# Node work between two edge stages, done in four chunks of 512 nodes, three of them inside the first edge stage

### What does this kernel compute?

```python
xn = layernorm(x)
update = segment_sum(edge_message(xn[src], edge_attr_128) * edge_weight, dst)   # first edge stage, 64 channels
out0 = bn(relu(bn(update)) @ w2 + b2)
x = x + out0 + mixing0(xn)              # mixing over all nodes: k/v norm, kv sums, gelu MLP
x = x + layernorm(x) @ weight.T + bias  # feed-forward
xn = layernorm(x)
up = xn @ W_up                          # 256 channels, gathered by src in the second edge stage
msg = segment_sum(edge_product(up[src], edge_attr_4, edge_attr_16), dst)        # second edge stage
x = x + norm(poly(msg)) + mixing1(xn)
x = x + gated_ffn(layernorm(x))
```

### What was edited?

Node work is cut into four chunks of 512 nodes. A chunk is a function of 22 steps `s`, each on one engine. Three chunks start at half-steps `CHAT` (186, 210 and 234; two half-steps to a step) of the first edge stage, after the mixing set, whose tiles now come each three steps and whose last products each two. The start of a chunk waits until the edge tiles `DONE` (144, 272, 400) have been added to `vacc`; a new flag from the data adds a pass if an edge tile of a chunk comes later than that. The column form of the three chunks is kept in a table `xnd` in HBM and read back after the stage; the fourth chunk runs after the stage. `MO` now holds the residual, `acc1` takes the place of `XT`, and `bu` is loaded at the start.

```diff
-AAT = MIX0 + 4 * NT + 6
+MPER = 3
+AAT = MIX0 + MPER * NT + 5
 H1AT = [AAT + 4 + 2 * i for i in range(8)]
-MOAT = [H1AT[-1] + 2 + 3 * i for i in range(8)]
+MOAT = [H1AT[-1] + 2 + 2 * i for i in range(8)]
+QN = 512
+CQ = NT // 4 - 1
+CHAT = [2 * MOAT[-1] + 4 + 24 * c for c in range(CQ)]
+DONE = [(c + 1) * QN * ET // N + 16 for c in range(CQ)]
...
-        U = arena[:, 18432:18432 + NPAD]
+        RC = arena[:, 16384:17408]
+        YC = arena[:, 17408:18432]
+        XC = arena[:, 26752:27776].rearrange("p (k n) -> p k n", k=2)
         gkv = r0.take(512)
         bkvr = r0.take(512)[0:1, :]
         bkv = r0.take(512)
...
 
+            def keep(g, c):
+
+                sp.wait_ge(S["s_cole"], 4 * g + 4)
+                sp.dma_start(xnd[:, c * 2 * QN:(c + 1) * 2 * QN], RC).then_inc(S["s_xnd"], 16)
+
+            def store_up(g, c):
+
+                sp.wait_ge(S["s_upr"], 2 * g + 2)
+                sp.dma_start(utab[QN * c:QN * c + QN, :].rearrange("(t p) h -> p t h", p=P),
+                             YC.rearrange("p (t d) -> p t d", d=D)).then_inc(S["s_utab"], 16)
+
...
+                for n in range(QT + 12):
+                    if n < QT:
+                        sp.wait_ge(S["s_e"], j * QT + max(n - 3, -1) + 2)
+                        sp.dma_start(EA[:, n % 3, :], A["eaT"][:, n * 512:(n + 1) * 512]).then_inc(eal[n % 3], 16)
+                    for c in range(CQ):
+                        if n == CHAT[c] // 2 + 18:
+                            keep(j * CQ + c, c)
+                            store_up(j * CQ + c, c)
+                sp.wait_ge(S["s_xnd"], (j + 1) * (16 * CQ))
+                sp.sem_inc(S["s_step"], 1)
...
-            sp.wait_ge(S["s_ue"], 4)
+            sp.wait_ge(S["s_u"], npass * CQ + 1)
+            sp.sem_inc(S["s_step"], 1)
+            sp.wait_ge(S["s_xnd"], npass * (16 * CQ))
+            sp.sem_inc(S["s_step"], 1)
+            for c in range(CQ):
+                sp.dma_start(YT[:, :, QN * c:QN * c + QN],
+                             xnd[:, c * 2 * QN:(c + 1) * 2 * QN].rearrange("p (k n) -> p k n", k=2)
+                             ).then_inc(S["s_yt"], 16)
...
-            sp.dma_start(shv.rearrange("p t k -> p (t k)"), A["sh"]).then_inc(S["s_utab"], 16)
-            for c in range(4):
-                sp.wait_ge(S["s_upr"], 2 * c + 2)
-                sp.dma_start(utab[512 * c:512 * c + 512, :].rearrange("(t p) h -> p t h", p=P),
-                             UPR[:, 4 * c:4 * c + 4, :]).then_inc(S["s_utab"], 16)
-            sp.wait_ge(S["s_utab"], UT)
+            sp.dma_start(shv.rearrange("p t k -> p (t k)"), A["sh"]).then_inc(S["s_yt"], 16)
+            store_up(npass * CQ, CQ)
+            sp.wait_ge(S["s_utab"], npass * (16 * CQ) + 16)
+            sp.sem_inc(S["s_step"], 1)
+            sp.wait_ge(S["s_yt"], UT)
...
+            def chunk(g, c, s):
+
+                if s == 1:
+                    act.wait_ge(S["s_u"], g + 1)
+                    act.activation(UC[0:H, :], ps[0:H, 6, :], ACT.Relu, bias=bnb[0:H, 3:4],
+                                   scale=bns[0:H, 3:4]).then_inc(S["s_ue"], 1)
+                if s in (5, 14):
+                    for i in range(2):
+                        act.wait_ge(S["s_row"], 4 * g + 2 * (s // 14) + i + 1)
+                        if s == 5 and i == 0 and c:
+                            act.wait_ge(S["s_xnd"], g * 16)
+                        act.activation(RC[:, i * QN:(i + 1) * QN], ps[:, 6 + i, :], ACT.Copy).then_inc(S["s_rowe"], 1)
+                if s in (7, 16):
+                    act.wait_ge(S["s_var"], 2 * g + s // 9 + 1)
+                    act.activation(std[:, 4 * c:4 * c + 4], var[:, 4 * c:4 * c + 4], ACT.Sqrt).then_inc(S["s_std"], 1)
+                if s in (10, 19):
+                    for k in range(2):
+                        act.wait_ge(S["s_col"], 4 * g + 2 * (s // 19) + k + 1)
+                        if s == 10:
+                            o = XC[:, k, :]
+                        elif c < CQ:
+                            o = RC[:, k * QN:(k + 1) * QN]
+                        else:
+                            o = YT[:, k, QN * c:QN * c + QN]
+                        act.activation(o, ps[:, 6 + k, :], ACT.Copy).then_inc(S["s_cole"], 1)
+                if s == 21:
+                    for i in range(2):
+                        act.wait_ge(S["s_up"], 2 * g + i + 1)
+                        act.activation(YC[:, i * QN:(i + 1) * QN], ps[:, 6 + i, :], ACT.Copy).then_inc(S["s_upr"], 1)
+
...
             with act.Fori(0, npass) as j:
                 for n in range(-3, QT + 7):
                     mix(j, n)
+                    chunks(j, 2 * n)
                     if n + 3 < QT:
...
                         edges(j, n + 2)
+                    chunks(j, 2 * n + 1)
...
                         outer(j, n)
-
-            for c in range(4):
-                act.wait_ge(S["s_u"], c + 1)
-                act.activation(U[half_of(c), NCH * c:NCH * (c + 1)], ps[half_of(c), c, 0:NCH], ACT.Relu,
-                               bias=bnb[half_of(c), 3:4], scale=bns[half_of(c), 3:4]).then_inc(S["s_ue"], 1)
-            rows_and_std(1)
-            cols_out(1)
-            rows_and_std(2)
-            cols_out(2)
-            for i in range(NT // 2):
-                act.wait_ge(S["s_up"], i + 1)
-                act.activation(UPR[:, 2 * i:2 * i + 2, :].rearrange("p t d -> p (t d)"), ps[:, 4 + i % 4, :],
-                               ACT.Copy).then_inc(S["s_upr"], 1)
+                act.wait_ge(S["s_xnd"], (j + 1) * (16 * CQ))
+
+            for s in range(22):
+                chunk(npass * CQ, CQ, s)
...
-                t, k = divmod(n - MIX0, 4)
+                t, k = divmod(n - MIX0, MPER)
                 if 0 <= t < NT and k == 0:
...
+            def chunk(g, c, s):
+
+                if s == 0:
+                    w = min(QN, NW - QN * c)
+                    if c:
+                        pe.wait_ge(S["s_upr"], g * 2)
+                    pe.matmul(ps[0:H, 6, 0:w], idd, vacc[:, QN * c:QN * c + w], start=True, stop=True).then_inc(S["s_u"], 1)
+                if s == 2:
+                    pe.wait_ge(S["s_ue"], g + 1)
+                    for o in range(2):
+                        pe.matmul(ps[:, 7 - o, :], w2g[0:H, o * P:(o + 1) * P], UC[0:H, :], start=True,
+                                  stop=True).then_inc(S["s_lw"], 1)
+                if s in (4, 13):
+                    if s == 4:
+                        pe.wait_ge(S["s_res"], 2 * g + 2)
+                    else:
+                        pe.wait_ge(S["s_ffr"], 2 * g + 2)
+                    for i in range(2):
+                        for t in range(2):
+                            for k in range(2):
+                                m = 4 * c + 2 * i + t
+                                tr = pe.transpose(ps[:, 6 + i, t * D + k * P:t * D + (k + 1) * P],
+                                                  MO[:, k, m * P:(m + 1) * P], ident)
+                        tr.then_inc(S["s_row"], 1)
+                if s in (9, 18):
+                    for k in range(2):
+                        for t in range(4):
+                            pe.wait_ge(S["s_ln"], 8 * g + 4 * (s // 18) + t + 1)
+                            tr = pe.transpose(ps[:, 6 + k, t * P:(t + 1) * P], YC[:, t * D + k * P:t * D + (k + 1) * P],
+                                              ident)
+                        tr.then_inc(S["s_col"], 1)
+                if s == 11:
+                    pe.wait_ge(S["s_cole"], 4 * g + 2)
+                    for o in range(2):
+                        for k in range(2):
+                            mm = pe.matmul(ps[:, 6 + o, :], wfT[:, k, o * P:(o + 1) * P], XC[:, k, :],
+                                           start=(k == 0), stop=(k == 1))
+                        mm.then_inc(S["s_ff"], 1)
+                if s == 20:
+                    pe.wait_ge(S["s_cole"], 4 * g + 4)
+                    for i in range(2):
+                        for t in range(2):
+                            for k in range(2):
+                                m = 2 * i + t
+                                if c < CQ:
+                                    x = RC[:, k * QN + m * P:k * QN + (m + 1) * P]
+                                else:
+                                    x = YT[:, k, QN * c + m * P:QN * c + (m + 1) * P]
+                                mm = pe.matmul(ps[:, 6 + i, t * D + k * P:t * D + (k + 1) * P], x, bu[:, k, :],
+                                               start=True, stop=True)
+                        mm.then_inc(S["s_up"], 1)
+
+            def chunks(j, h):
+
...
+                for c in range(CQ):
+                    if h == CHAT[c]:
+                        pe.wait_ge(S["s_rmw"], (j * NB) * 20 + DONE[c] + 1)
+                        pe.wait_ge(S["s_moe"], (j + 1) * 8)
+                    chunk(j * CQ + c, c, h - CHAT[c])
+
             with pe.Fori(0, npass) as j:
                 for n in range(-3, QT + 5):
...
```

(182 more changed lines are left out.)

4 lines of the change are left out of this document (removed).

### What did one profiled run look like?

How to read it: one execution, slowest core, us unless ns; L and a number is a source line. 1 busy time by engine, 2 the same in 40 slices (tenths; PEclk the granted TensorE clock), 3 DMA queues, 4 the chain that set the end, 5 groups by cost and what they waited for, 6 DMA issues and landing times.

```text
span 1592.4 us, 39588 instructions
## 1 busy us (share of the span) xinstructions
PE 1287.9 (81%) x13341; PEld 756.7 (48%) x13341; DVE 937.6 (59%) x2511; ACT 577.8 (36%) x1852; POOL 957.2 (60%) x1004
## 2 busy tenths in 40 slices
PE   3588788787787778657688999889888888885999
PEld 2355455455554445435344444444444454433567
DVE  5545555555433444346366676777677776768873
ACT  3233233333333333223344345445445432232520
POOL 0677777777777777700467777777777777730000
PEclk9679889898889888788699899999999999987999
DMA  6423333333333333230433333334333433420001
GB/s 220 113 67 86 74 80 80 80 81 80 81 80 81 81 81 80 48 106 38 123 105 110 112 104 114 111 111 113 111 111 108 114 112 112 114 82 1 0 14 39
DMA packets 78907, 141.72 MB, mean 89 GB/s; under 512 B 25434, under 2 KB 34170, under 8 KB 78200
## 3 DMA queue, kind: packets, MB, share of 16 engines
q0 software_dynamic: 40000, 81.98, 19.7%
q1 hardware_dynamic: 38712, 57.24, 11.9%
HBM read 134.46 MB, written 4.67 MB: 87 GB/s over the span
## 4 chain that ended last, share of the span: by engine, by line
PE 37%; POOL 20%; issue 17%; DVE 14%; DMA 5%; ACT 4%; DVEq 2%; SPq 0%; POOLq 0%; PEldq 0%; ACTq 0%
POOL ring L423 18%; PE ps L967 5%; PE ps L953 5%; DVE arena L1388 5%; PE ps L940 5%; PE ps L1120 3%; DMA ring<-mtab,src 3%; PE ps L1111 3%; PE ps L783 2%; POOL arena L432 2%; DVE arena L1386 2%; PE ps L989 2%; ACT wfT L594 2%; PE ps L796 1%; PE ps L976 1%
## 5 line engine op out<-in xcount | busy, mean ns | idle before, releaser
L432 POOL DMA_INDIRECT arena<-utab,src x500 | 475.8, 952 | 258.0 <-issue 146.7
L423 POOL DMA_INDIRECT ring<-mtab,src x500 | 481.2, 962 | 196.6 <-issue 189.0
L1250 DVE TENSOR_TENSOR arena<-ps,ring 128x1024 f32<-128x1024 f32 x125 | 153.1, 1224 | 284.5 <-PE ps L783 271.9
L1388 DVE TENSOR_TENSOR arena<-ps,arena 128x768 f32<-128x768 f32 x250 | 226.5, 948 | 0.0
L582 ACT ACTIVATE arena<-ps 128x512 f32<-128x512 f32 x195 | 117.5, 602 | 274.5 <-PE ps L940 262.4
L953 PE MATMUL ps<-arena 64*128 64x256 f32 x1008 | 150.3, 418 | 70.7 <-DVE arena L1388 69.4
L967 PE MATMUL ps<-arena 128*8 128x128 f32 (+1 forms) x4000 | 174.2, 319 | 0.0
L783 PE MATMUL ps<-arena,ring 128*64 128x128 f32 x2000 | 161.4, 312 | 0.0
L953 PEld LDWEIGHTS ps<-arena 64*128 64x128 f32 x1008 | 91.4, 194 | 142.2 <-issue 104.8
L774 PE MATMUL ps<-ring 128*32 128x97 f32 x1000 | 50.3, 275 | 128.4 <-DMA ring<-mtab,src 126.4
L940 PE MATMUL ps<-arena 64*64 64x256 f32 (+1 forms) x1560 | 141.7, 436 | 13.2 <-DMA arena<-in_rbf 8.4
(11 more groups left out here) (229 smaller groups left out, 1778.7 us busy)
## 6 DMA issues: line engine op xcount, KB each, us to landing
arena<-in_eaT SPq DMA_DIRECT2D x125, 256.0 KB
ring<-mtab,src POOLq DMA_INDIRECT x500
arena<-utab,src POOLq DMA_INDIRECT x500
arena<-in_rbf SPq DMA_DIRECT2D x132, 32.0 KB
ring<-in_fw SPq DMA_DIRECT2D x2, 1024.0 KB, 5.5
utab<-arena SPq DMA_DIRECT2D x4, 512.0 KB, 4.0
XT<-in_xT SPq DMA_DIRECT2D x2, 1000.0 KB
out<-XT SPq DMA_DIRECT2D x15, 128.0 KB, 1.7
```

What stands on the lines that cost most here:

```text
L423: pool.indirect_dma_start(MR[:, n % 4, k, 0:H], None, mtab, bass.IndirectOffsetOnAxis(ap=src[:, 4 * n + k:4 * n + k + 1], axis=0)).then_in ...
L432: pool.indirect_dma_start(G1[:, n % NSLOT, k, :], None, utab, bass.IndirectOffsetOnAxis(ap=src[:, 4 * n + k:4 * n + k + 1], axis=0)).then_ ...
L1250: dve.tensor_tensor(RM[:, n % 2, :, :, :], ps[:, 1, 0:P].rearrange("p (t q) -> p t q", t=4).unsqueeze(3).broadcast_to([P, 4, KH, WIN]), SW ...
L1388: return dve.tensor_tensor(q[:, :, 3 * part - 2:3 * part + 1, :], tp[:, :, part + 1:part + 2, :].broadcast_to([P, 4, 3, H]), x[:, :, 1:4, ...
```

### What were the times without the change?

| what | value |
|---|---|
| time, median of 3 runs | 1590.6 us (1589.48 to 1592.89) |
| span of the profiled execution | 1592.4 us |
| PE busy | 1287.9 us (81%) |
| DVE busy | 937.6 us (59%) |
| ACT busy | 577.8 us (36%) |
| POOL busy | 957.2 us (60%) |
| first edge stage, gathers | 45.0 to 677.3 us (start of the first and the last) |
| second edge stage, gathers | 768.3 to 1411.1 us |

### What was expected?

The prediction took GpSimd's gathers to bound the first edge stage and a serial chain of node work to bound the gap after it. Its sum was 1590.6 - 30 + 8 = 1568.6 us, rounded to 1568, range 1556 to 1582.

### Did it help?

Faster: a run takes 1.6% less time than it did.

The changed kernel takes 1564.03 us (1563.63 to 1568.55, 4 runs) against 1590.04 us before (1588.52 to 1592.89, 4 runs). The ratio is 0.984, with a 95% interval of 0.9826 to 0.9854: 26.0 us less. Predicted were 1568 us, with a range of 1556 to 1582.

A forecast was written before the change was run, and what follows sets the result against it.

The forecast's parts named there:

- GpSimd sets the pace of the first stage, and the other engines have room: In the first edge stage: gathers of 0.945 us each set the pace; TensorE waits 126.4 us in all for rows.
- A chunk behind the stage is a chain of 22 steps with nothing to overlap: Between the stages: one chunk alone takes 36 us plus the store's 3.73 us, so the gap is 30 us shorter.
- The third chunk's last steps delay the end of the stage by 5 us: In the first stage's drain: VectorE's final additions stand behind the chunk's statistics and normalisation, costing an estimated 5 us.
- The steps with a chunk slow the stage by 3 us: In steps 93 to 125: a chunk adds about 1 us of TensorE work per step; 3 us allowed.
- The sum, 1568 us: Whole kernel: 1590.6 us less 30 us for the gap plus 8 us given back, 1568.6 us, rounded to 1568.
- The way to a slower time: In the first stage: TensorE's in-order waits add 1 us to each of 32 steps, ending near 1600 us; slower 0.05.

### Why was the prediction right, and which of its terms were mis-sized?

The kernel became 26.0 us faster (1590.04 to 1564.03 us, ratio 0.984, 0.9826 to 0.9854) because three of four chunks of node work now run in the first edge stage, in time that TensorE, VectorE and ScalarE had free while GpSimd's gathers set the pace. The gap between the stages shrank from 69.7 us to 36.4 us, and 7.4 us were lost again in the drain of the first stage, the time from its last gather to its last addition.

- **GpSimd sets the pace of the first stage, and the other engines have room.** Right. The last gather starts at 677.2 us with the chunks and at 677.3 us without. With only the mixing set moved closer in the old kernel, the time was 1590.55 us (ratio 0.9993, 0.9983 to 1.0002), and its last gather started at 677.3 us too.
- **A chunk behind the stage is a chain of 22 steps with nothing to overlap; the gap becomes about 40 us (36 and the store's 3.73).** The mechanism was right and the size a little too high: 36.4 us, of which the store takes 2.93 us and the chain 33.5 us, 1.5 us a step where 1.6 us was assumed (22 of which are 35.2 us, rounded up to 36). With two chunks behind the stage the gap was 69.8 us and the time 1590.44 us, that of the kernel before (ratio 0.9992, 0.9977 to 1.0007). So the gain is one of place: a chunk inside cost nothing until the drain, a chunk behind cost 33.4 us.
- **The third chunk's last steps delay the end of the stage by 5 us, since VectorE's additions stand behind its statistics and normalisation.** The place was right, the size was 7.4 us (697.7 to 705.1 us), and the reason holds for a part only. The additions come in blocks of 20, and by the starts and ends of the last two blocks 3.2 us passed on VectorE: the chunk's statistics until 685.54 us stood ahead of the last block but one, and its normalisation among that block's additions. What the step left out is the other 4.2 us, in which VectorE's additions stood behind copies that came late: in TensorE's order the chunk's products stand ahead of the stage's contractions. Its last transposes and its last product (687.81 and 690.28 us) ran ahead of the last contraction, whose final matmul started at 696.0 us in place of 685.6 us, and VectorE waited 1.92 us for the copy of it before the last 20 additions. The two are tied together, as the transposes waited for VectorE's normalised rows, and no run separates them. With the third chunk ending six steps earlier the additions ended at 697.5 us and the kernel took 1557.71 us; with two steps earlier, at 700.9 us and 1560.61 us. The two times stand in the order of their drains, though their ranges of runs overlap; that the place and not the amount of work makes the delay rests on the ends of the additions.
- **The steps with a chunk slow the stage by 3 us.** This term was mis-sized: no slowing is seen. The first gather started at 45.2 us and the last at 677.2 us, against 45.0 and 677.3 us, although TensorE was busy 34.22 us of 40 in the middle of the chunks.
- **The sum, 1568 us.** It adds up to 22 us saved (1568.6 us, rounded down); measured were 26.0 us. The gap saved 33.3 us and not 30, the stage lost nothing and not 3, and the drain lost 7.4 us and not 5.
- **The way to a slower time, that in-order waits on TensorE starve the gathers.** The waits exist, but they cost time only in the drain: the last gather starts when it did before.

One thing stays open. In the profiled executions the second stage's gathers take 642.8 us before (768.3 to 1411.1) and 638.0 us after (742.5 to 1380.5), which makes the two spans differ by 30.6 us where the medians differ by 26.0 us. The span before, 1592.4 us, lies above those of the 19 runs of this kernel that were recorded beside the experiments (1588.2 to 1592.2 us). The change also puts the second stage's accumulator elsewhere in memory. The profiled executions of the four kernels with the new place show 635.9 to 638.9 us for these gathers, the two with the old place 641.4 and 642.8 us; yet the kernel with two chunks behind the stage has the new place, shows 638.9 us and took 1590.44 us as a whole, as before. So whether a part of the 4.8 us belongs to the change is not shown.

### What carries over to other kernels?

Serial work between two stages can cost next to nothing when it is cut into pieces that start as soon as their part of the data is final and are put into a stage whose pace another engine sets; the wait of the busiest engine for that pace (here 126.4 us on gathered rows) is a first measure of the room. Let the last such piece end before the stage drains: in the drain the pace is no longer set by the slow engine, and the piece's work and waits stand in front of the stage's own last work on every engine that both use (7.4 us here; with the piece ending six steps earlier the additions ended where they did before, and the kernel took 6.3 us less). A piece that must run alone costs its full chain of handovers, 33.4 us for a quarter of what took 69.7 us as a whole, so count the pieces that stay outside, not the share of work.

### What did the runs show of the hardware?

Alone in the gap the fourth chunk also runs at a lower clock. Busy time and granted clock of the changed kernel in a stretch of the stage, in one at the end of its drain and in four of the gap:

```profile
core 0: us, PE busy (x) PEld busy (x) DVE busy (x) ACT busy (x) POOL busy (x), PEclk, DMA share, GB/s
673.00:676.40 3.40, 3.40 (x10) 1.24 (x10) 0.00 (x0) 0.25 (x1) 2.49 (x4) 1.00 0.13 25
...
697.00:705.00 8.00, 0.00 (x0) 0.00 (x0) 3.57 (x21) 0.00 (x0) 0.00 (x0) 0.69 0.00 1
705.00:712.00 7.00, 5.61 (x6) 1.46 (x6) 0.77 (x2) 0.77 (x1) 0.00 (x0) 0.50 0.46 158
712.00:720.00 8.00, 4.00 (x17) 3.04 (x16) 4.32 (x15) 1.95 (x4) 0.00 (x0) 0.50 1.05 394
720.00:726.00 6.00, 5.31 (x10) 2.05 (x8) 0.75 (x1) 0.65 (x2) 0.00 (x0) 0.67 1.08 400
724.00:726.00 2.00, 2.00 (x5) 0.57 (x3) 0.75 (x1) 0.00 (x0) 0.00 (x0) 1.00 1.01 422
```

The granted clock (PEclk) is the last column but two. TensorE has no matmul from 697 to 705 us, while VectorE adds, and from 705 to 720 us it has 0.50, the lower of its two levels (1.2 GHz). The feed-forward product of eight matmuls then takes 5.16 us (720.96 to 726.12 us), where the same product of the third chunk, in the stage, took 3.44 us from 672.94 us on at a granted clock of 1.00 (2.4 GHz, the first row). The mean of 0.67 over that stretch would make 5.16 us into 3.46 us at 1.00 (an estimate from these rows), so the clock accounts for the difference; from 724 to 726 us it is 1.00 again. With two chunks behind the stage the product took 5.23 and 6.36 us. The Trainium skill, page "TensorE: Matmul & The Clock Gate", section "What's actually happening", says that the throttled state is the default and that activity releases it. These rows agree, with 0.50 behind the idle stretch and 1.00 once the product has run for a while. So a piece that is left alone can pay for its gaps a second time, in the clock: 1.7 us for this product.
